# Gated attention with eight experts: another order of work between the last attention pair and the first expert

## The diff under test

The last pair's transposes and weighted values come ahead of work for other pairs; on VectorE the indices of the first four pairs (`index`) come behind the last residuals, and `places(0)` behind `choices(1)`. GpSimd no longer normalises pairs 6 and 7: it makes their inverse deviation and a shift, and ScalarE applies them. The high part of the first four pairs moves from ScalarE to GpSimd, and so do those of two weight units (`W_ACT` 6 to 4). The 16 copies to `xe` go 10 to ScalarE and 6 to VectorE, in other banks and another order. The first two `up` stages run in halves, eight batches each, with the last two dispatches in between. The counts of `keep_busy` change.

```diff
--- before.py
+++ after.py
...
@@ -211,11 +212,14 @@
         BVY_PS, RWM_PS = p6[:, 256:256 + C], p6[:, 384:384 + E]
         IDLE = pT2[:, 512:1024]
-        COUNT_PS = [pT2[:, 0:512], BANKS[3]]
-        XE_PS = [(p6[:, :], p7[:, :]), (pT2[:, 0:512], pT2[:, 512:1024]), (BANKS[0], BANKS[1]),
-                 (BANKS[2], p6[:, :]), (p7[:, :], pT2[:, 0:512]), (pT2[:, 512:1024], BANKS[3]),
-                 (BANKS[2], p6[:, :]), (p7[:, :], pT2[:, 0:512])]
+        COUNT_PS = [pT2[:, 0:512], p7[:, :]]
+        XE_PS = [(p6[:, :], pT2[:, 0:512]), (pT2[:, 512:1024], BANKS[0]), (BANKS[1], BANKS[2]), (BANKS[3], p6[:, :]),
+                 (pT2[:, 0:512], pT2[:, 512:1024]), (p6[:, :], p7[:, :]),
+                 (pT2[:, 0:512], pT2[:, 512:1024]), (p6[:, :], p7[:, :])]
+        XE_BY_DVE = [(3, 0), (3, 1), (4, 1), (5, 1), (6, 1), (7, 1)]
+        XE_BY_ACT = [(n, a) for n in range(NP) for a in range(2) if (n, a) not in XE_BY_DVE]
         ld_x = [sem(f"ld_x{h}") for h in range(2)]
...
@@ -320,12 +327,12 @@
         XH = NP // 2
         ACT_UNITS = [0, 0, 1, 2, 3, 4, 4, 4]
-        W_ACT = 6
-        POOL_UNITS = [0, 1, 2, 3, 4, 4, 4, 4]
-        XE_ACT = 2 * XH + 2
+        W_ACT = 4
+        POOL_UNITS = [0, 1, 2, 2, 2]
+        POOL_NORM = NP - 2
         TURN_COLL_AT = [13, 14, 15, 16]
         TURN_OUT_AT = [26, 27, 28, 29]
         COLLECT_AT = [27, 28, 29, 30]
@@ -446,25 +453,39 @@
             def remainder_x(i):
                 pairs = X_PARTS[i]
-                pool.wait_ge(xn2_hi_ready, i + 1)
+                if i == 0:
+                    g.tensor_copy(xn2_hi[:, pairs, :], xn2[:, pairs, :]).then_inc(xn2_hi_pool, 1)
+                    pool.wait_ge(xn2_hi_pool, 1)
+                else:
+                    pool.wait_ge(xn2_hi_ready, i)
                 g.tensor_tensor(xn2_lo[:, pairs, :], xn2[:, pairs, :], xn2_hi[:, pairs, :].bitcast(F32),
                                 ALU.subtract).then_inc(xn2_lo_ready, 1)
-            done = 0
-            for p in range(NP):
+            def deviation(p):
                 pool.wait_ge(x2_stats, p + 1)
                 then(g.tensor_scalar(veps2[:, p:p + 1], mv2[:, p, 1:2], EPS, None, ALU.add))
                 g.tensor_tensor(rstd2[:, p:p + 1], veps2[:, p:p + 1], mhalf[:, p:p + 1], ALU.pow
                                 ).then_inc(rstd2_ready, 1)
                 pool.wait_ge(rstd2_ready, p + 1)
+            done = 0
+            for p in range(POOL_NORM):
+                deviation(p)
                 g.tensor_scalar(xn2[:, p, :], x2[:, p, :], mv2[:, p, 0:1], rstd2[:, p:p + 1],
                                 ALU.subtract, ALU.mult).then_inc(xn2_ready, 1)
-                for u in range(done, POOL_UNITS[p]):
-                    remainder(u)
-                done = POOL_UNITS[p]
                 if p == LATE:
+                    pool.wait_ge(xn2_ready, XH)
                     remainder_x(0)
+                    continue
+                if p < LATE:
+                    for u in range(done, POOL_UNITS[p]):
+                        remainder(u)
+                    done = POOL_UNITS[p]
+            for p in range(POOL_NORM, NP):
+                deviation(p)
+                g.tensor_scalar(shift2[:, p:p + 1], mv2[:, p, 0:1], rstd2[:, p:p + 1], -1.0, ALU.mult, ALU.mult
+                                ).then_inc(shift2_ready, 1)
             remainder_x(1)
             remainder_x(2)
@@ -699,25 +720,26 @@
                 keep_busy(IDLE, 1)
             transpose_probs(NP - 1, 0)
+            transpose_probs(NP - 1, 1)
             turn_a(NP - 2)
             turn_x2(LATE)
-            transpose_probs(NP - 1, 1)
             weighted_values(NP - 1, 0)
+            weighted_values(NP - 1, 1)
             project(NP - 2)
-            weighted_values(NP - 1, 1)
             turn_x2(5)
             logits(4)
             keep_busy(IDLE, 1)
+            turn_a(NP - 1)
             logits(5)
-            turn_a(NP - 1)
-            keep_busy(IDLE, 2)
+            keep_busy(IDLE, 1)
             project(NP - 1)
             turn_x2(6)
             keep_busy(IDLE, 1)
+            turn_x2(7)
             logits(6)
-            turn_x2(7)
-            keep_busy(IDLE, 2)
+            keep_busy(IDLE, 1)
             logits(7)
+            keep_busy(IDLE, 4)
             def counts(g):
@@ -734,7 +756,10 @@
                 pe.wait_ge(disp_ready, 1 if n < XH else 2 if n < XH + 2 else 3)
-                pe.wait_ge(xn2_hi_ready, 1 if n < XH else 2 if n < XH + 2 else 3)
+                if n < XH:
+                    pe.wait_ge(xn2_hi_pool, 1)
+                else:
+                    pe.wait_ge(xn2_hi_ready, 1 if n < XH + 2 else 2)
                 pe.wait_ge(xn2_lo_ready, 1 if n < XH else 2 if n < XH + 2 else 3)
                 if n == XH - 1:
@@ -742,11 +767,13 @@
                 elif n == XH:
                     pe.wait_ge(xe_ready_act, 3)
                 elif n == XH + 1:
-                    pe.wait_ge(xe_ready_act, 4)
+                    pe.wait_ge(xe_ready_dve, 2)
                 elif n == XH + 2:
-                    pe.wait_ge(xe_ready_act, 2 * XH)
+                    pe.wait_ge(xe_ready_act, 7)
+                    pe.wait_ge(xe_ready_dve, 3)
                 elif n == XH + 3:
-                    pe.wait_ge(xe_ready_dve, 2)
+                    pe.wait_ge(xe_ready_act, 8)
+                    pe.wait_ge(xe_ready_dve, 4)
                 for k, part in ((0, xn2_hi), (1, xn2_lo)):
                     for a in range(2):
                         q = slice(64 * a, 64 * a + 64)
@@ -756,13 +783,11 @@
                             put.then_inc(xe_ps, 1)
             counts(0)
-            keep_busy(IDLE, 8)
+            keep_busy(IDLE, 12)
             counts(1)
-            keep_busy(IDLE, 2)
-            for n in range(NP):
+            keep_busy(IDLE, 6)
+            for n in range(XH + 2):
                 dispatch(n)
-            pe.wait_ge(xe_ready_act, 2 * XH)
-            keep_busy(BANKS[1], 3)
             def three_passes(out, lhs_hi, lhs_lo, rhs_hi, rhs_lo):
@@ -770,26 +795,44 @@
                 mm(out, lhs_lo, rhs_hi, start=False, stop=False)
                 return mm(out, lhs_hi, rhs_lo, start=False, stop=True)
-            def up(m):
+            def weights_of(m):
                 e, c = divmod(m, FC)
-                if m < 2:
-                    pe.wait_ge(xe_ready_act, XE_ACT)
-                    pe.wait_ge(xe_ready_dve, 2 * NP - XE_ACT)
-                else:
-                    pe.wait_ge(u_ready, m - 1)
                 if c == 0:
                     if 2 * e < W_ACT:
                         pe.wait_ge(w_hi_ready, 2 * e + 2)
                     else:
                         pe.wait_ge(w_hi_late, 2 * e + 2 - W_ACT)
                     pe.wait_ge(w_lo_ready, 2 * e + 2)
-                rhs_hi, rhs_lo = (xe[:, k, e, :, :].rearrange("c b s -> c (b s)") for k in range(2))
+            def up(m, batches=slice(0, B)):
+                e, c = divmod(m, FC)
+                if m >= 2:
+                    pe.wait_ge(u_ready, m - 1)
+                weights_of(m)
+                lo, hi = batches.start * CAP, batches.stop * CAP
+                rhs_hi, rhs_lo = (xe[:, k, e, batches, :].rearrange("c b s -> c (b s)") for k in range(2))
                 for k in range(2):
-                    last = three_passes(pS[m % 2][:, 512 * k:512 * k + ES], w_hi(e, k)[:, 128 * c:128 * c + 128],
+                    last = three_passes(pS[m % 2][:, 512 * k + lo:512 * k + hi], w_hi(e, k)[:, 128 * c:128 * c + 128],
                                         w_lo[:, e, k, 128 * c:128 * c + 128], rhs_hi, rhs_lo)
-                last.then_inc(hg_ps, 1)
+                if batches.stop == B:
+                    last.then_inc(hg_ps, 1)
+            def slots_ready(half):
+                pe.wait_ge(xe_ready_act, (6, len(XE_BY_ACT))[half])
+                pe.wait_ge(xe_ready_dve, (2, len(XE_BY_DVE))[half])
+            slots_ready(0)
+            up(0, slice(0, NP))
+            dispatch(6)
+            up(1, slice(0, NP))
+            dispatch(7)
+            slots_ready(1)
+            up(0, slice(NP, B))
+            up(1, slice(NP, B))
             def down(m):
@@ -857,7 +900,7 @@
             M = E * FC
             for m in range(M + 2):
-                if m < M:
+                if 2 <= m < M:
                     up(m)
                 if m >= 2:
                     down(m - 2)
@@ -975,7 +1018,10 @@
                 pairs = X_PARTS[i]
-                act.wait_ge(xn2_ready, pairs.stop)
+                if i < 2:
+                    act.wait_ge(xn2_ready, pairs.stop)
+                else:
+                    act.wait_ge(xn2_act, 2)
                 sc.activation(xn2_hi[:, pairs, :], xn2[:, pairs, :], ACT.Copy).then_inc(xn2_hi_ready, 1)
             values_in(0)
@@ -996,20 +1042,21 @@
                 for u in range(done, ACT_UNITS[p]):
                     round_w(u)
                 done = ACT_UNITS[p]
-            round_x(0)
             exps(NP - 1, 0)
```

(53 more changed lines are left out.)

## The computation

```python
# x: (16, 64, 128), ctx: (16, 64, 128), 8 experts, hidden width 512
x = x + tanh(g_xattn) * cross_attention(layernorm(x), ctx)      # 16 heads of 8
xn = layernorm(x)
logits = xn @ router_w + router_b                               # top 2 of 8 experts
probs, experts = softmax(top_k(logits, 2))
# each batch: an expert takes at most 19 tokens; a token's place is its rank among the expert's tokens
xe = place(xn, experts, pos)                                    # (8 experts, 16*19 slots, 128)
h = xe @ w_c_fc + b_c_fc; g = xe @ w_gate + b_gate
o = silu(h * g) @ w_c_proj + b_c_proj
x = x + tanh(g_ffn) * sum_k probs_k * o[expert_k, pos_k]
```

## Baseline

| what | value |
|---|---|
| time, median of 3 (lowest to highest) | 127.98 us (126.38 to 128.11) |
| the profiled execution, its span | 126.29 us, 124.5 us |
| busy share of TensorE, VectorE, ScalarE, GpSimd | 89%, 62%, 59%, 48% |
| mean granted TensorE clock | 0.967 of full |
| matmul records, all | 1133 |

### Its profile

The page is one execution under the profiler, slowest core; times in us unless marked ns, Lnnn a source line. Parts: engine busy times, 40 slices in busy tenths (PEclk is TensorE's granted clock), DMA queues, the critical chain, the costliest instruction groups (busy, mean ns, idle before and its releaser), DMA issues.

```text
span 124.5 us, 3027 instructions
## 1 busy us (share of the span) xinstructions
PE 111.3 (89%) x1133; PEld 92.2 (74%) x1133; DVE 77.7 (62%) x207; ACT 73.8 (59%) x166; POOL 59.4 (48%) x92
## 2 busy tenths in 40 slices
PE   4997596999999999977899999999999999999770
PEld 4884483777978798866797889888889887885450
DVE  0479999699999998794717734345534335352151
ACT  0476499679777795549516676665476675245310
POOL 6085269405766798674950699999700000000000
PEclk9999999999999999998559999999999999999997
DMA  1980999999000000000000000000000000000005
GB/s 41 314 117 8 318 358 345 349 345 309 16 3 5 8 0 0 0 5 0 0 0 0 8 0 0 0 0 0 0 5 0 3 0 0 0 0 5 0 0 168
DMA packets 12060, 8.50 MB, mean 68 GB/s; under 512 B 2239, under 2 KB 9998, under 8 KB 12046
## 3 DMA queue, kind: packets, MB, share of 16 engines
q1 hardware_dynamic: 10694, 7.59, 20.5%
q10 hardware_dynamic: 1352, 0.73, 2.2%
HBM read 7.78 MB, written 0.52 MB: 67 GB/s over the span
## 4 chain that ended last, share of the span: by engine, by line
PE 70%; ACT 10%; DVE 8%; DMA 4%; issue 3%; POOL 1%; SPq 0%; DVEq 0%; ACTq 0%
PE pT L800 14%; PE pS L769 8%; PE pS L771 7%; PE pS L770 7%; PE p L602 6%; PE pT L580 5%; DMA x_sb<-in_x_dram 4%; PE pT L498 3%; PE pS L560 2%; ACT xe L1023 2%; ACT vbd L936 2%; PE p L847 2%; PE pT L833 2%; PE p L854 2%; ACT pT L964 1%
## 5 line engine op out<-in xcount | busy, mean ns | idle before, releaser
L1266 DVE SCALAR_TENSOR_TENSOR hg<-pS,bT,hs 128x304 f32<-128x304 f32 x32 | 17.1, 533 | 27.1 <-ACT hs L1040 27.1
L1040 ACT ACTIVATE hs<-pS,bT 128x304 f32<-128x304 f32 x32 | 16.4, 514 | 23.5 <-PE pS L771 23.2
L800 PE MATMUL pT<-z,wp_sb 128*128 128x304 f32 x64 | 22.2, 429 | 1.0 <-ACT z L1046 0.4
L770 PE MATMUL pS<-xe,w_lo 128*128 128x304 f32 x64 | 19.8, 310 | 0.0
L1046 ACT ACTIVATE z<-hg 128x304 f32<-128x304 f32 x32 | 14.3, 448 | 0.3 <-DVE hg L1266 0.3
L770 PEld LDWEIGHTS pS<-xe,w_lo 128*128 128x128 f32 x64 | 12.6, 198 | 1.2
L769 PE MATMUL pS<-xe,w_hi_first 128*128 128x304 f32 x32 | 13.1, 408 | 0.0
L800 PEld LDWEIGHTS pT<-z,wp_sb 128*128 128x128 f32 x64 | 10.3, 189 | 3.1 <-issue 1.6
L769 PE MATMUL pS<-xe,w_hi_last 128*128 128x304 f32 x32 | 12.4, 386 | 0.0
L443 POOL TENSOR_TENSOR w_lo<-w_raw,w_hi_first 128x512 fp32r<-128x512 f32 x8 | 10.1, 1274 | 2.4 <-DVE disp L1228 2.2
L443 POOL TENSOR_TENSOR w_lo<-w_raw,w_hi_last 128x512 fp32r<-128x512 f32 x8 | 10.3, 1285 | 0.6
(11 more groups left out here) (195 smaller groups left out, 248.8 us busy)
## 6 DMA issues: line engine op xcount, KB each, us to landing
w_raw<-in_L_ffn_w_c_fc_dram SPq DMA_DIRECT2D x8, 256.0 KB, 6.5
w_raw<-in_L_ffn_w_gate_dram SPq DMA_DIRECT2D x8, 256.0 KB, 6.4
wp_sb<-in_L_ffn_w_c_proj_dram SPq DMA_DIRECT2D x8, 256.0 KB, 7.4
x_sb<-in_x_dram SPq DMA_DIRECT2D x2, 256.0 KB, 4.5
c_sb<-in_ctx_dram ACTq DMA_DIRECT2D x2, 256.0 KB, 5.0
out_dram<-c_sb SPq DMA_DIRECT2D x1, 256.0 KB, 2.4
out_dram<-c_sb SPq DMA_DIRECT2D x2, 128.0 KB, 2.2
wkv_sb<-in_L_xattn_Wkv_dram ACTq DMA_DIRECT2D x1, 128.0 KB, 5.8
```

The costliest lines, as they stand in the source:

```text
L770: mm(out, lhs_lo, rhs_hi, start=False, stop=False)
L800: last = mm(pT2[:, 0:ES], wp_sb[:, e, c, :], z[:, m % 3, :], start=(c == 0), stop=(c == FC - 1))
L1040: sc.activation(hs[:, m % 2, :], pS[m % 2][:, 0:ES], ACT.Identity, bias=bfc_sb[:, e, c:c + 1]).then_inc(h_ready, 1)
L1266: v.scalar_tensor_tensor(out=hg[:, m % 2, :], in0=pS[m % 2][:, 512:512 + ES], scalar=bg_sb[:, e, c:c + 1], in1=hs[:, m % 2, :], op0=ALU.ad ...
```

## Timing with the edit

New time over old: 1.0148, so slower.

The changed kernel took 128.63 us (median of 4 runs, 127.63 to 129.28), the kernel before 127.3 us in the same comparison: ratio 1.0148, 95% interval 1.0094 to 1.0202. It is slower.

A forecast was written before the change was run, and what follows sets the result against it. One chain through three engines was taken to set the experts' start: first dispatch +1.1, table load and shared copies -1.2, clock -0.6, split -0.2, so about 0.9 us earlier into stage three; 127.1 us, range 125.2 to 128.4.

The forecast's parts named there:

- The last residual 0.9 us earlier: Last pair's residual, at 51.14 us before: about 0.9 us earlier, nothing between the weighted-value groups and no indices first on VectorE.
- The one-hot rows: End of the router on VectorE: to follow the earlier last residual, near 54.6 us instead of 55.6.
- The fillers, not the router, set the second count and the first dispatch: TensorE behind the last residual: 5.6 us of fillers against 2.5; second count about 55.9 us, first dispatch 57.5, before 56.4.
- Table load out of the way and copies shared, worth 1.2 us: Slot copies between dispatch and experts: shared, with ScalarE's table load out of the way, 1.2 us less.
- Full clock on the first two stages, worth 0.6 us: First two up stages on TensorE: at full clock instead of half, some 0.6 us less.
- The way named as the strongest to the other side: Fillers delay dispatch, the clock falls while dispatch awaits copies, doubled loads cost about 1.5 us more: 129.5 us.
- The split, worth 0.2 us: First two up stages in halves: first half can start after eight copies, though weights load twice; 0.2 us less in sum.
- The experts behind it keep their pace: Expert stages behind stage three: pace unchanged, so the gain of about 0.9 us into stage three remains.

## Looking back

### Why the prediction was wrong

The prediction was 127.1 us, a little faster; the kernel takes 128.63 us and is 1.5% slower (ratio 1.0148). **The main cause is TensorE's clock**, which the prediction held at full on the first two expert stages. The granted clock still falls to 0.50 once in this part of the kernel, and for about as long as before (about 6.8 us), but about 4.5 us later against the rest of the work: on the second halves of stages zero and one and on stages two and three, all paced by TensorE, where before it lay on dispatches, fillers, waits and most of stages zero and one. With six filler calls (matmuls whose result nobody reads, about 1.5 us) in TensorE's waits between the fourth dispatch and the second halves, and nothing else, the clock stayed at 1.00, stage three came 2.03 us earlier, and the kernel took 126.79 us, ratio 0.9997 (0.9936 to 1.0058): in the total time the loss was gone.

Point by point; offsets are from the start of the last pair's subtraction on VectorE, 44.42 us before and 45.83 after; the place of a stage is the start of its `hidden` on ScalarE. Stage 31, the last, came 70.03 us behind the point before and 71.64 after.

- *The last residual 0.9 us earlier:* right, a little large. 6.04 us behind the point instead of 6.72, so 0.68. The one-hot rows were to be 1.0 us earlier; they ended 0.44 earlier (10.73 instead of 11.17). The postponed indices (0.6 us) now stand behind the residual, and the difference of the two largest logits, now ahead of the rows, took 0.62 us instead of 0.16 while GpSimd was at work.
- *The fillers, not the router, set the second count and the first dispatch:* right. The second count stayed (11.20 after, 11.22 before) though its input was ready 0.44 earlier; the first dispatch came 0.79 later (predicted 1.1). It was wrong to hold that as pure loss: with the old filler counts the dispatch came 0.83 earlier, but the clock was low for 10 us and the kernel took 129.05 us.
- *Table load out of the way and copies shared, worth 1.2 us:* not reached. From the first dispatch to the end of the last slot copy it was 5.30 us before (56.42 to 61.72) and 5.91 after (58.62 to 64.53); with the split undone alone it was 4.62 (58.41 to 63.03), so 0.68 less.
- *Full clock on the first two stages, worth 0.6 us:* this is the step that failed most. It held for the first halves (0.11 us a matmul) and not for the second (0.21): at 64.2 us, in the wait for the last slot copies, the clock fell. Holding it was worth 2.03 us at stage three and, behind a second cost named below, 1.15 us at stage 31 (71.64 after, 70.49 with the clock held). The way named as the strongest to the other side, that the clock falls all the same, is what happened; its time of 129.5 us was 0.9 high.
- *The split, worth 0.2 us:* wrong in sign. The first halves did begin 2.38 us earlier than the first stage before, but they stand ahead of the last two dispatches, so the last slot copies came at 64.0 to 64.5 us, and 24 half matmuls at 0.11 us take 2.6 us where 12 whole ones at 0.14 take 1.7. At full clock, with the split undone, stage 0 came 1.05 us earlier (19.02 instead of 20.07) and stage 31 0.28 earlier. With the split undone alone, no filler added, the kernel took 127.57 us, ratio 1.0043 (0.9997 to 1.009), so the split and the place of the half-clock stretch hang together.
- *"The experts behind it keep their pace":* right from stage 4 on, and it missed GpSimd. The change moved two high parts of weights from ScalarE to GpSimd and left it two more low parts behind the router, so GpSimd is busy with weights up to 69.2 us after (64.0 before), into VectorE's small operations ahead of the third gate. At half clock that hides behind TensorE: two units put behind GpSimd's later work on the collect matrices gave only 0.22 us alone (127.74 us, ratio 1.0137), in an execution whose clock fell 0.9 us sooner. At full clock it shows: the same move took stage 31 from 70.49 to 69.59, 0.90 us. With the cost of the halves, this is why the held clock brought the kernel to a ratio of 1.00 and not to the gain that was predicted.

While GpSimd was busy, a VectorE operation of 0.16 us took up to 1.07 us, and with GpSimd idle 0.16 again. The Trainium skill, page "SBUF — State Buffer", section "Who interferes with whom", says that these two engines share one pair of ports, which a VectorE instruction with two inputs in SBUF contends for with a GpSimd instruction that reads SBUF, and one in a two-port mode with any, and that the loser waits for the whole of the other's instruction. The lengthening fits that rule for the operations with two inputs: a pair of 1.44 us ended at 67.87 us and GpSimd's operation at 67.78. The one of up to 1.07 us has one input, and no run here shows its mode, or the ports themselves. On the clock, the page "TensorE: Matmul & The Clock Gate" of the Trainium skill, in "Part 1: The HAM clock gate", says that it has two levels, set by how busy TensorE has been. The traces agree on the levels, with 1.00 and 0.50 and nothing lasting between; that busy time alone decides when the clock falls they do not show. With the split undone alone TensorE was busy for 1.35 and 1.31 of 2.00 us at 60 to 64 us and the clock stayed at 1.00; after the change it was busy for 1.45 and 1.99 there and the clock fell at 64.2.

What is shown is what the half-clock stretch costs the changed kernel. What is not shown is how much the kernel before pays for its own, since its clock was never held. An estimate from rows: from its first matmul of stage zero to that of stage two it took 3.04 us (62.47 to 65.51, mostly at 0.50), and with whole stages at full clock 2.23 us (63.14 to 65.37), so about 0.8 us. By that estimate the later place of the stretch is only part of the difference between the two kernels; the halves and GpSimd's work, which cost 1.05 and 0.90 us at full clock, can be the rest. Also open: why the clock falls where it does, and what fillers in the waits, whole stages and GpSimd's later units give together, which was not run. With the fillers and GpSimd's later units the total is level with before (126.61 us, ratio 0.9997, 0.9948 to 1.0046); among executions that by their mean clock lack a further half-clock stretch near 23 to 27 us, long ahead of the change, it is 0.42 us ahead (medians 125.94 and 126.36 us), as its trace is (0.44 us).

### What to carry to other kernels

Where a trace has a half-clock stretch, ask what it lies on: here 6.8 us of it, under half stages and stages that TensorE paces, cost 2.03 us by stage three. A change that fills one idle stretch should be followed to the next one behind it, and to what a helper engine's added work now runs beside. Where both kernels have such a stretch, hold the clock in both before putting the difference down to it. Interleaving half stages with the dispatches that feed the other halves delays those dispatches; compare the last copy's time, not the first stage's start.

### What the runs showed of the hardware

- With fewer fillers ahead of the dispatch the half-clock stretch was longer, not just earlier: about 10 us (60.0 to 70.2) against 6.8, with TensorE busy for 1.35 of 2.00 us in the middle of it (62 to 64 us). With GpSimd's later units alone an equal wait came about 1 us into the stretch, which lasted 6.8 us (61.95 to 68.8).
- A wait of 1.81 us in the experts was followed by a fall of the clock: with the split undone TensorE was busy for 0.31 of 2.00 us at 68 to 70 us, and the clock was 0.50 at 72 to 74 us; that stretch lasted about 3.4 us (71.25 to 74.7). With six fillers as well, a wait of 1.38 us at the same gate was not followed by one.
- The same idle time did not always bring the clock down: at 20 to 22 us TensorE was busy for 0.76 of 2.00 us in the profiled executions before and after alike, and at 24 to 26 us the clock was 1.00 before and 0.50 after.
- GpSimd at work stretched VectorE operations on 8 values a partition from 0.16 or 0.17 to as much as 1.08 us; the larger gate (128 x 304, one input in PSUM) kept its 0.53 us (64.76 us with the split undone and the clock held, GpSimd busy from 64.53 to 65.82).
